# Cross-attention and grouped feed-forward on one core: the values' matmuls stand behind a later tile's scores, and the shifted maximum in front of the copies

### Which function is being tuned?

```python
q, k, v = layernorm(x) @ w_q.T, ctx @ w_k.T, ctx @ w_v.T          # split into heads
scores = q @ k.T / sqrt(32) + rel_emb[i - j + 1023]
attn = softmax(where(mask, scores, -1e9))
x = x + concat_heads(attn @ v) @ w_o.T
h = layernorm(x)                                                  # 8 groups of 512 tokens
x = x + gelu(h @ w1[e] + b1[e]) @ w2[e] + b2[e]
```

### What was edited?

It moves each group of values' matmuls from the end of one step to the next step, behind the scores and in front of the transposes; moves VectorE's product for `o_head` one step later (t = 5); and puts VectorE's shifted maximum directly behind the reduction, in front of the reciprocal and the copies of that step. GpSimd's program is the same text in both: its split of `o` stands at t = 5, in front of the split of the second tile at t = 6.

```diff
-    VALUES_NEXT = {5: (0,), 7: (1, 2, 3)}
-    VALUES_AFTER = {1: (4,), 3: (5, 6, 7)}
+    VALUES_NEXT = {6: (0,)}
+    VALUES_AFTER = {0: (1, 2, 3), 2: (4,), 4: (5, 6, 7)}
...
 # VectorE
-                    if t == LAG + 1 and real(n, 2):
+                    if t == LAG + 2 and real(n, 2):
...
                             accum_out=neg_max[:, col:col + 1]).then_inc(bias_done, 1)
+                    if t in BY_DMA and real(n):
+                        dve.wait_ge(bias_done, QT * n + t + 1)
+                        if real(n, 2):
+                            dve.wait_ge(probs_ready, QT * n + t - 2 * QT + 1)
+                        dve.tensor_scalar(neg_max_scaled[:, p, BY_DMA[t]:BY_DMA[t] + 1], neg_max[:, col:col + 1],
+                                          PROBS_LOG_SCALE, None, ALU.add).then_inc(scaled_max, 1)
                     if t == 1 and real(n, 1):
...
                         dve.tensor_copy(probs_T[:, m_par, 4 * h:4 * h + 4, columns(unit)],
...
-                    if t in BY_DMA and real(n):
-                        (the same statement, removed here)
...
 # TensorE, behind the scores of step t
                         ins.then_inc(scores_ready, 1)
+                    if t in VALUES_NEXT and real(n, 1):
+                        for kt in VALUES_NEXT[t]:
+                            weighted_values(i if p == 1 else i - 1, 1 - p, n, kt)
+                    if t in VALUES_AFTER and real(n, 2):
+                        for kt in VALUES_AFTER[t]:
+                            weighted_values(i - 1, p, n, kt)
                     for idx in range(first_item[t], PER if t == QT - 1 else first_item[t + 1]):
...
                         ins.then_inc(item_ready, 1)
-                    if t in VALUES_NEXT and real(n, 1):
-                    ...
-                    if t in VALUES_AFTER and real(n, 2):
-                    ...
```

More of the change, by code:

```diff
@@ L1091, in head @@
                         ins.then_inc(item_ready, 1)
-                    if t in VALUES_NEXT and real(n, 1):
-                        for kt in VALUES_NEXT[t]:
-                            weighted_values(i if p == 1 else i - 1, 1 - p, n, kt)
-                    if t in VALUES_AFTER and real(n, 2):
-                        for kt in VALUES_AFTER[t]:
-                            weighted_values(i - 1, p, n, kt)
             with pe.If(all_kept == 1):
```

### What did one profiled run look like?

How to read it: one execution, slowest core, us unless ns; L and a number is a source line. 1 busy time by engine, 2 the same in 40 slices (tenths; PEclk the granted TensorE clock), 3 DMA queues, 4 the chain that set the end, 5 groups by cost and what they waited for, 6 DMA issues and landing times. The chain is left out here.

```text
span 2008.0 us, 43654 instructions
## 1 busy us (share of the span) xinstructions
PE 1937.3 (96%) x13682; PEld 1069.4 (53%) x13682; DVE 1411.2 (70%) x2467; ACT 1161.9 (58%) x2007; POOL 667.0 (33%) x726
## 2 busy tenths in 40 slices
PE   7999988999999999999999998999999999999999
PEld 5444435666666666666666665444444444444444
DVE  5765638898988989898988986755556464546542
ACT  4333328888888888889888885532323232323321
POOL 1010005666666666666666664000000000000000
PEclk9999999999999999999999999899999999999999
DMA  6786769888887888888877885634435253434110
GB/s 224 201 223 193 219 186 251 192 201 187 204 186 191 198 190 195 190 203 186 201 189 193 194 191 127 218 120 155 136 133 171 98 193 113 144 126 149 66 42 21
DMA packets 528972, 341.49 MB, mean 170 GB/s; under 512 B 415824, under 2 KB 465104, under 8 KB 528848
## 3 DMA queue, kind: packets, MB, share of 16 engines
q1 hardware_dynamic: 510016, 295.45, 57.7%
q0 software_dynamic: 18896, 45.19, 7.2%
HBM read 216.20 MB, written 42.47 MB: 129 GB/s over the span
## 5 line engine op out<-in xcount | busy, mean ns | idle before, releaser
L955 DVE CUSTOM_DVE_ANT_0 biased<-ps_attend,skew 128x1024 f32<-128x1024 f32 x512 | 624.2, 1220 | 101.3 <-PE ps_attend L1067 89.9
L1084 PE MATMUL ps_attend<-ident,probs 128*128 128x128 f32 x3072 | 430.0, 277 | 29.6 <-ACT probs_T L1019 27.6
L1006 ACT ACTIVATE probs<-biased,neg_max 128x1024 f32<-128x1024 f32 x384 | 442.7, 1157 | 14.6 <-DVE neg_max L955 13.2
L1084 PEld LDWEIGHTS ps_attend<-ident,probs 128*128 128x128 f32 x3072 | 351.3, 141 | 154.8 <-ACT probs_T L1019 83.0
L1294 ACT ACTIVATE hidden<-ps_feed,b1T 128x512 f32<-128x512 f32 x128 | 87.9, 687 | 497.7 <-PE ps_feed L1463 497.6
L1463 PE MATMUL ps_feed<-xT,w_cut 128*128 128x512 f16 x1536 | 351.7, 380 | 4.3 <-issue 2.7
L1473 PE MATMUL ps_feed<-w_cut,h_cut 128*128 128x512 f16 x1536 | 349.8, 379 | 0.0
L1067 PE MATMUL ps_attend<-k_parts,q_parts 128*128 128x512 f16 x1024 | 309.6, 384 | 7.4 <-PEq L87 4.4
L882 POOL TENSOR_TENSOR qk_cut<-probs,qk_cut 128x1024 f16<-128x1024 f32 x128 | 275.0, 2148 | 10.6
L1047 PE MATMUL ps_attend<-probs_T,v_head 128*32 128x256 f32 x3072 | 273.4, 385 | 0.0
L1391 DVE CAST h_cut<-hidden 128x512 f16<-128x512 f32 x128 | 54.4, 425 | 281.8 <-ACT hidden L1294 281.8
(11 more groups left out here) (95 smaller groups left out, 1871.5 us busy)
## 6 DMA issues: line engine op xcount, KB each, us to landing
weights_in<-in_w SPq DMA_DIRECT2D x128, 512.0 KB, 4.8
skew<-rel_scratch SPq DMA_DIRECT2D x64, 960.0 KB, 5.6
q_parts<-q_scratch SPq DMA_DIRECT2D x64, 256.0 KB, 3.1
k_parts<-k_scratch SPq DMA_DIRECT2D x128, 128.0 KB, 2.8
c_in<-in_ctx SPq DMA_DIRECT2D x8, 1024.0 KB, 5.9
x_in<-in_x POOLq DMA_DIRECT2D x8, 1024.0 KB, 6.7
k_scratch<-qk_cut SPq DMA_DIRECT2D x32, 256.0 KB, 2.5
v_scratch<-v_out SPq DMA_DIRECT2D x32, 256.0 KB, 2.5
```

Of the source, the lines that this page charges most:

```text
L955: dve.tensor_tensor_reduce(out=biased[:, t % 4], in0=ps[:, 2 * (t % 2):2 * (t % 2) + 2].rearrange("p b k -> p (b k)"), in1=skew[:, p, at:a ...
L1006: act.activation(probs[:, slot_of(unit)], biased[:, unit % 4], ACT.Exp, bias=bias, scale=-1.0, accum_out=row_sum[:, par, tile:tile + 1]).t ...
L1084: ins = pe.transpose(bank[:, k * P:(k + 1) * P], probs[:, slot_of((t - LAG) % QT), kt * P:(kt + 1) * P], ident[:])
```

### How fast was the old version?

| | before |
|---|---|
| time, median of 3 runs | 2013.38 us (2013.37 to 2013.62) |
| profiled execution: time, span | 2009.57 us, 2008.0 us |
| busy over the span: TensorE, VectorE, ScalarE, GpSimd | 96%, 70%, 58%, 33% |
| busy from 900 to 1000 us (attention): TensorE, VectorE, ScalarE, GpSimd | 97.12, 89.61, 89.08, 65.42 us |
| granted TensorE clock, 900 to 1000 us | 1.00 |

### Faster or slower?

Change in run time: -1.7%.

The kernel takes 1979.07 us (median of 4 runs, 1972.90 to 1981.68) after 2013.38 us before; the ratio is 0.983, with a 95% interval of 0.9804 to 0.9857. The forecast was 1978 us. The profiled execution took 1981.68 us, the slowest of the four.

What follows compares the result with a forecast made beforehand. A ring of waits among TensorE, VectorE and ScalarE bounds attention; its gains can't be added and are capped at about 1.25 us a head. Expecting 0.55 us, 64 x 0.55 is 35 us less: 1978 us, range 1942 to 2016.

Steps and rivals of the forecast that it cites:

- A ring of waits among three engines: Attention: TensorE, VectorE and ScalarE wait in turn, none saturated; a head lasts 14.60 us and can shrink by about 1.25 us at most.
- 0.55 us a head: Attention: the expected shortening of each head, 64 x 0.55 us or 35 us in all.
- the two moves that the forecast priced: Attention: scores in front of three values' pieces (0.80 us), and shifted maximum before a copy (most of 1.25 us a head).
- The 0.80 us in front of step 0's scores: Step 0: VectorE idles 0.80 us while three values' pieces hold TensorE 1.44 us; scores in front can remove this.
- the 1.25 us a head: Attention: TensorE's weight loads wait this long for ScalarE's copies; earlier exponentials from the moved shifted maximum remove most of it.
- with most of a head to spare: Attention: GpSimd and the DMA transposes get o and the values' buffer release a little later, with this much slack.
- The way to a slower time: Steps 0 and 4: 1.44 us of values precede the transposes; 0.2 us a head net added gives 2026 us; slower had chance 0.15.

### Why was the prediction right?

**The cause.** TensorE had weighted-values matmuls standing in front of the next tile's scores, and VectorE, which reads each tile's scores, stood idle behind them. With the values behind the scores, and VectorE's product for `o_head` a step later, the kernel takes 1979.05 us even if the shifted maximum stays where it was; with that moved too it takes 1979.07 us. The new order of the values, with the product's move that goes with it, is the whole measured gain (ratio 0.9836, 0.9820 to 0.9853). VectorE's reductions did not become faster (1.22 us each in both): from one product to the next a head went from 14.57 to 14.00 us on average between 600 and 1200 us, and VectorE's wait for scores from 56.3 us to 9.9 us in that stretch. The product's move was not run by itself; step 4's scores set the start of its reduction before (0.83 us behind them, where waiting reductions begin 0.81 to 0.88 us behind theirs), so a gain of its own is unlikely, but not excluded.

**Point by point.**

- *A ring of waits among three engines, gains of which can't be added; 0.55 us a head, 35 us in all.* Right in size: attention became 33.5 us shorter, 0.52 us a head, and the time 34.3 us. In part this is luck. The 0.55 us was chosen and not added up: the other two engines were said to have about as much slack, but by the table of before VectorE was idle for 10.4 and ScalarE for 10.9 of 100 us, about 1.5 and 1.6 us of a head. Of the two moves that the forecast priced, the shifted maximum brought nothing by itself, and with the values of step 0 moved as well the gain was 8 us; the rest came with the other groups of values and the product's move, to which it gave no price.
- *The 0.80 us in front of step 0's scores can go.* The wait went, but its worth was over-read. With only the three pieces in front of step 0 moved, and the shifted maximum first, the kernel took 2002.70 us, 8.2 us less than before. The copy behind the reduction then waited 0.43 us for its transposes. What the forecast left out of the gains is the other groups: with everything else of the new order in place, putting the two single pieces back in front of the scores raised the ratio by 0.0080 and putting the second three back by 0.0071, 16 and 14 us. The first three were not put back in this way, so their worth as the last group to move isn't known. In front of the scores of these other groups the trace of before lists no wait of VectorE, but for 0.16 us at step 6 in every second head, and yet with the rest in place each was worth more than the 8 us: the longest idle time marks a place where the lag shows, and does not rank the gains. At step 4 the wait was even hidden, as VectorE's product filled it (901.35 to 901.83 us).
- *The shifted maximum in front of a copy makes two exponentials a head start earlier, and takes most of the 1.25 us a head for which TensorE waits for ScalarE's copies.* This step failed. Moved alone it took 2012.15 us against 2010.91 us (ratio 1.0005, 0.9995 to 1.0014). ScalarE's wait for it did fall, from 54.2 to 24.2 us over 600 us, but VectorE's small instruction, hidden behind the copy for 0.06 us before, stood bare: from the maximum's read-out to the next reduction it was 1.00 us in place of 0.66 at step 4. The forecast counted what the receiving engine gets and priced the move on the giving engine at nothing. That this price is what kept the time is not shown: the 0.80 us stop in front of step 0's scores had stayed as well. TensorE's waits for ScalarE's copies fell with the order of the values, without the shifted maximum moved from 51.3 to 24.3 us over 600 us. They did not go as a whole: after the change 0.7 us of them is left, but TensorE's transposes wait 32.5 us for ScalarE's exponentials and its copy of the reciprocals.
- *GpSimd and the transposes by DMA get `o` and the release of buffers later, with most of a head to spare.* True for them as far as the waits show (TensorE's list after has none for the transposes by DMA), but it missed the engine that mattered. VectorE's product for `o_head` reads the finished values; left at step 4 it waited 0.59 us a head there, and the kernel took 2015.36 us, more than before. The move to step 5 is a condition of the gain.
- *The way to a slower time: the values now stand in front of the transposes, whose copies stand in front of VectorE's next tile.* It exists, 0.32 us a head of waiting in front of those copies, where VectorE's waits for scores fell from 1.37 to 0.23 us a head. With the shifted maximum left behind the copies it is 0.71 us a head, at the same time of the kernel.

The Trainium skill, "Perfetto Trace Analysis", section "Identifying Performance Opportunities", says that a gap that keeps coming back on the engine that should be busy can mean too few buffers for the next tile, and that one should make what it waits for start sooner. The trace agrees with the second and not with the first: step 0's bank pair had been read by 906.8 us, and its scores began at 908.42 us, held up by the order of TensorE's work.

What the shifted maximum brings on top of the new order is small: in the two traces a head takes 14.00 us with it and 14.04 us without, about 2.5 us in all. The times of the two kernels are equal, and their intervals leave room for more than that either way.

### What carries over to other kernels?

On an in-order engine that feeds another, put work that nobody waits for soon behind the instruction that the next engine needs, and look at every place where it stands in front of one, not only at the one with the longest idle time: a wait shows where the lag comes out, others can be hidden by work that fills them, and they appear once that is gone. When such work moves later, move its readers later too; a product left one step too early gave back the whole gain. Before pulling a small dependent instruction forward, price it on its own engine, where it may have been hidden behind something long; here that price was 0.62 us a head, and the time did not fall.

### What did the runs show of the hardware?

With the shifted maximum alone moved, the instruction of VectorE that needs the maximum of the reduction directly in front of it started 0.21 us after the start of the 0.08 us read-out (903.40 to 903.61), and the copy behind it another 0.18 us later. In the kernel before, with the independent copy next, the copy started at the read-out's own time (902.98), and the small instruction cost 0.06 us behind it. The Trainium skill, "VectorE: DVE Perf Modes", section "The DRAIN you can't avoid", says that the flush between two instructions does not make it safe to read the engine's own result, which a semaphore does, and that in a chain of eight copies a semaphore after each cost nothing extra. The kernel holds to the first with a wait on the reduction's semaphore; the second does not carry over to a wait on the result just made, for which these rows show 0.34 us at step 4.
